# The scaled q of the two-block Householder steps takes a zero row in PSUM as second operand

## The diff under test

The two values of q scaled by inv_h are made with scalar_tensor_tensor, which multiplies by the scalar and adds two zeros read from row 4 of the turn's PSUM bank. Before, tensor_scalar multiplied in SBUF alone. The zeros are written once in each of the two banks, ahead of the steps. The one-block steps (line 1064) stay as they are.

```diff
                 dve.wait_ge(q_ready, k + 1)
-                at(dve.tensor_scalar(qn[:, :], qcol[:, :], inv_h, None, ALU.mult))
+                at(dve.scalar_tensor_tensor(qn[:, :], qcol[:, :], inv_h, at_row(p_here, 4), ALU.mult, ALU.add))
                 done(11)
...
             link(dve.memset(xr[:, :], 0.0))
+            for p_here in p_turn:
+                link(dve.memset(at_row(p_here, 4), 0.0))
             link(dve.tensor_tensor(at_row(p_turn[1], 3), A[:, :, 0], below[:, :, 0], ALU.mult))
```

## What the kernel has to compute

```python
h = jnp.maximum(_layernorm(x, axis=-1), 0.0)
x = x + gnn(h, adj, W1, W2, W3)          # three (adj * adj) @ (h @ W), relu between; 256 -> 512 -> 1024 -> 256
h = jnp.maximum(_layernorm(x, axis=-1), 0.0)
# second layer, spectral
deg = jnp.sum(A, axis=0) + jnp.sum(A, axis=1) - jnp.diagonal(A)
L_norm = d_inv_sqrt[:, None] * (jnp.diag(deg) - A) * d_inv_sqrt[None, :]
_, U = jnp.linalg.eigh(L_norm)           # 256 x 256
agg = jnp.einsum('mn,bnd->bmd', U.T, h)
out = jax.nn.relu(agg @ W1 + b1) @ W2 + b2
x = x + jnp.einsum('nm,bmd->bnd', U, out)
```

## Baseline

| | |
|---|---|
| profiled execution, time | 2315.77 us |
| its span | 2314.0 us |
| PE busy (matmul) | 2259.6 us, 98% |
| DVE busy (VectorE) | 2005.7 us, 87% |
| ACT busy (ScalarE) | 1149.3 us, 50% |
| POOL busy (GpSimd) | 1172.5 us, 51% |
| granted TensorE clock | 0.999 |
| line 997, first and last start | 22.1 and 773.2 us |
| PE, DVE busy from 22 to 778 us (756 us) | 723.18, 710.78 us |

### Profiler output for the unedited kernel

The page is one execution under the profiler, slowest core; times in us unless marked ns, Lnnn a source line. Parts: engine busy times, 40 slices in busy tenths (PEclk is TensorE's granted clock), DMA queues, the critical chain, the costliest instruction groups (busy, mean ns, idle before and its releaser), DMA issues.

```text
span 2314.0 us, 47926 instructions
## 1 busy us (share of the span) xinstructions
PE 2259.6 (98%) x12586; PEld 1898.6 (82%) x12586; DVE 2005.7 (87%) x10807; ACT 1149.3 (50%) x2901; POOL 1172.5 (51%) x1889
## 2 busy tenths in 40 slices
PE   7999999999999999999999999999999999999999
PEld 5777777877787788887777788888888888899998
DVE  7999999999999988888888889999999995447776
ACT  5455555555555555554444444454444444345554
POOL 6445554444555555555554567545555554353332
PEclk9999999999999999999999999999999999999999
DMA  3000000000000000000000000000000001024443
GB/s 103 28 28 10 28 28 27 21 28 28 28 10 28 28 29 28 28 28 28 19 28 28 28 29 19 28 19 28 28 28 28 28 28 37 19 67 130 134 133 107
DMA packets 90033, 90.16 MB, mean 39 GB/s; under 512 B 5376, under 2 KB 89088, under 8 KB 89856
## 3 DMA queue, kind: packets, MB, share of 16 engines
q1 hardware_dynamic: 89856, 88.23, 12.0%
HBM read 54.66 MB, written 33.55 MB: 38 GB/s over the span
## 4 chain that ended last, share of the span: by engine, by line
PE 69%; DVE 24%; ACT 4%; issue 2%; POOL 1%; DVEq 0%; POOLq 0%; ACTq 0%
PE ps L1533 53%; PE ps L1723 10%; DVE A L963 3%; DVE qn L997 2%; DVE A L967 2%; PE ps L1455 2%; ACT squares L711 2%; DVE xrow_sb L972 2%; ACT root_s L713 2%; DVE prods L1000 2%; DVE sc L981 1%; DVE ps L1015 1%; PE ps L1733 1%; DVE sc L984 1%; DVE qcol L986 1%
## 5 line engine op out<-in xcount | busy, mean ns | idle before, releaser
L503 POOL COPY Eb<-sc 128x1 f32<-128x1 f32 (+1 forms) x254 | 47.1, 186 | 525.4 <-DVE v L988 292.3
L1533 PE MATMUL ps<-agg2T,w 128*128 128x256 f32 x1024 | 239.8, 379 | 0.0
L1533 PE MATMUL ps<-hid2T,xin 128*128 128x256 f32 x1024 | 236.2, 379 | 1.6 <-ACT h2T L756 1.6
L1533 PE MATMUL ps<-weightT,hid 128*128 128x256 f32 x1024 | 236.6, 380 | 0.0
L1533 PE MATMUL ps<-w,aggT 128*128 128x512 f32 x512 | 231.4, 593 | 0.0
L1533 PEld LDWEIGHTS ps<-weightT,hid 128*128 128x128 f32 x1024 | 189.3, 191 | 35.4 <-issue 13.0
L1533 PEld LDWEIGHTS ps<-hid2T,xin 128*128 128x128 f32 x1024 | 189.5, 190 | 26.3 <-ACT h2T L756 1.9
L1533 PEld LDWEIGHTS ps<-agg2T,w 128*128 128x128 f32 x1024 | 189.2, 191 | 24.2
L756 ACT ACTIVATE hid2T<-ps 128x512 f32<-128x512 f32 x256 | 151.1, 590 | 95.9 <-PE ps L1533 93.2
L1164 DVE SCALAR_TENSOR_TENSOR ahead<-ps,ne,ahead 128x14 f32<-128x14 f32 (+1 forms) x1024 | 190.2, 228 | 0.0
L1161 DVE RECIPROCAL ps<-ahead 128x14 f32<-128x14 f32 (+1 forms) x1024 | 187.8, 229 | 0.1
(11 more groups left out here) (386 smaller groups left out, 6326.7 us busy)
## 6 DMA issues: line engine op xcount, KB each, us to landing
xl<-in_x_dram SPq DMA_DIRECT2D x64, 256.0 KB, 2.8
xr<-in_x_dram SPq DMA_DIRECT2D x64, 256.0 KB, 2.9
x_dram<-xr SPq DMA_DIRECT2D x64, 256.0 KB, 2.3
xin<-x_dram SPq DMA_DIRECT2D x64, 256.0 KB, 2.8
out_dram<-xin SPq DMA_DIRECT2D x64, 256.0 KB, 2.2
w<-in_L_gnn_W_dram SPq DMA_DIRECT2D x1, 2048.0 KB, 10.3
w<-in_L_gnn_W_dram SPq DMA_DIRECT2D x1, 1024.0 KB, 12.3
w<-in_L_gnn_W_dram SPq DMA_DIRECT2D x1, 512.0 KB, 5.4
```

The costliest lines, as they stand in the source:

```text
L503: pool.tensor_copy(Eb[:, bass.ds(k, 1)], sc[:, 4:5])
L1533: ins = pe.matmul(dst, a, b, start=start, stop=stop, skip_group_check=plan_.units[i][0][0] in "PG")
```

## On the chip

The kernel now needs 1.6% less time.

The changed kernel takes 2277.3 us (median of 4 runs, 2276.29 to 2277.79) beside 2314.86 us for the kernel before (also 4 runs): 37.6 us less, a ratio of 0.9837 (95% interval 0.982 to 0.9854). The profiled execution took 2277.42 us, with a span of 2275.7 us and a granted clock of 0.999.

What follows compares the result with a forecast made beforehand. VectorE was taken to set the pace of the two-block steps; it loses 42 us of work, but TensorE's 30.4 us of idle time limits the saving to 30 us: 2314.7 - 30 = 2284.7, predicted 2285 us, range 2276 to 2297.

Steps and rivals of the forecast that it cites:

- the operation was slow because of GpSimd: Two-block steps, line 997: the scaled q, 548 ns on average, seems held until a running GpSimd tensor_tensor is over.
- the operand in PSUM avoids the hold-up: Line 997: with a PSUM operand the new form should take about 217 ns every time, whatever GpSimd does.
- the strongest rival that the prediction named: Hold-up belongs to the step's place or SBUF operand; new form held as long, about 2316 us; no separate chance given.
- The price of the free operation: Line 997, 127 times: 217 instead of 548 ns each, so VectorE loses 42 us of work.
- the gain reaches the end: All that comes later waits on the two-block steps, so their 30 us saving should reach the kernel's end.
- the cap: Two-block steps: TensorE's idle time before the new column, 30.4 us, limits the gain; 30 us taken as the saving.
- TensorE's own matmuls bound the steps: Two-block steps: once TensorE's 30.4 us idle time before the column is gone, its matmuls set the pace.

## Review

### Why the prediction was right, and which term it mis-sized

The main cause. Before, the scaled q of the two-block steps (the first 127, on both 128-row blocks) was a tensor_scalar with all its data in SBUF, and 43 of 127 times it was held until a running GpSimd tensor_tensor had ended: 69.6 us in all, 548 ns on average beside a median of 220. With a zero row in PSUM as second operand it takes 207 ns every time, 26.3 us in all. The kernel went from 2314.86 to 2277.3 us.

- That the operation was slow because of GpSimd was right. With VectorE's tensor_scalar left as it was and most of GpSimd's sums in these steps cut to 32 columns per block (the rest of each sum is left out), so that they took 0.32 instead of 1.27 us, the mean of the operation fell to 288 ns and the kernel to 2284.07 us.
- That the operand in PSUM avoids the hold-up was right. With the same new form, but the zero row in SBUF, the mean was 540 ns and the kernel took 2314.49 us. So the strongest rival that the prediction named, in which the new form is held just as long, comes true where the row is put in SBUF.
- The price of the free operation was near: 217 ns was forecast and 207 measured, so 42 us of VectorE's work against 43.3.
- That the gain reaches the end was right: the two-block steps became 38.8 us shorter and the span 38.3 us.
- The step that failed is the cap: "TensorE can't follow by that much", which took TensorE's shown wait for the new column, 30.4 us, as about the most that it could give, and 30 us as the saving. Measured were 37.6 us. TensorE gave 30.3 us of idle time and another 8.5 us of busy time, with the number of matmuls unchanged at 3904. A matmul of 256 columns is recorded as 379 ns long, while 8 in a row take 1.89 us, so they start about 0.216 us apart ((1890 - 379) / 7). When TensorE has to wait, the last matmul before the wait is not overlapped by a next one, so by these records up to 0.16 us (379 - 216 ns) of each wait counts as busy. The cap left that out. Taken from start to start instead, less the distance at which matmuls of the same two shapes usually follow each other, TensorE's pauses before the transpose of the new column were 44.6 us in all before the change and 8.2 us after. It was the width of the range and not the cap that held the time, which lies inside the range of 2276 to 2297 us, but near its lower end, and 8 us below the 2285 us given as likeliest.
- That TensorE's own matmuls bound the steps once its wait for the column is gone did not come true in most of them. Making the new operation a second time in each step added 14.2 us to VectorE's busy time, these steps grew by 10.9 us, and the kernel took 2287.22 us.

The rows behind the overlap of matmuls, from the kernel after: the group by form in the two-block steps (busy us, mean ns, idle before), and eight of them in the timeline (start us, duration us).

```profile
L1535 PE MATMUL ps<-hid2T,w 128*128 128x256 f32 x176 | 41.6, 379 | 0.0
```

```profile
381.26 1.89 PE L1535 MATMUL ps<-hid2T,w 128*128 128x256 f32 x8
```

The Trainium skill, page "SBUF — State Buffer", section "Who interferes with whom", says that a VectorE instruction in a two-port mode, or with two SBUF inputs against a GpSimd instruction that reads SBUF, contends with GpSimd for a port pair that both share, and that whichever issues first blocks the other until it ends. The traces agree for the most part: with both inputs in SBUF the new form averaged 540 ns, and the tensor_scalar 548 ns; 41 of its 43 held operations had begun after GpSimd's tensor_tensor, and of 13 that began 55 to 174 ns before one, 11 were free. The other two were held although their records begin first. That the tensor_scalar ran in a two-port mode is not shown by any run. The page also says that an instruction with at most one SBUF input, outside those modes, does not contend with GpSimd; the 204 to 217 ns of the form with its zeros in PSUM agree with that.

### What to carry to other kernels

When a small VectorE operation has a mean far above its median, look at what GpSimd runs at its start and whether both end together; if all its data are in SBUF, an operand in PSUM can take it out of the conflict. Price a saving by the hold-up itself (here 41.7 us of excess, 37.6 us of time). TensorE's shown idle time understated its waits here, as part of each stood in its busy time: compare the busy time for the same matmuls as well.

### What the runs showed that was not expected

An operation of one element per partition was not held. In the later steps, which work on one 128-row block, the scaled q is still a tensor_scalar with all its data in SBUF (line 1064). In the kernel before, 34 of its 127 began during a GpSimd tensor_tensor of over 600 ns; all of these took 202 to 207 ns, and 25 were over before GpSimd's operation was. The Trainium skill, page "VectorE: DVE Perf Modes", section "Mode 2×_2P — use both read ports for one tensor", asks for an outermost non-unit dimension that is even, or odd and equal for source and destination. The pair of values has such a dimension, the single value has none; that the pair was held and the single value was not agrees with this, but no run tests it further.

Another VectorE operation of 207 ns cost far less than its 207 ns: with the new operation made twice, the two start 0.13 us apart, and the 127 added ones brought 14.2 us of busy time, 0.11 us each.
